# Query and key fills of one rotation part for 512 tokens, rotated once for two fills, with products in three slots

**Profile.** One profiled execution on the slowest core, in us unless ns is written; L12 is line 12 of the kernel. 1 busy time (PEld: TensorE's weight loads), 2 busy tenths in 40 slices (PEclk: granted clock), 3 DMA queues, 4 the chain that ended last, 5 costly groups with the idle time before them and its releaser, 6 DMA issues. The chain is left out here.

```text
span 2067.1 us, 47387 instructions
## 1 busy us (share of the span) xinstructions
PE 2002.2 (97%) x14400; PEld 1892.7 (92%) x14400; DVE 1641.2 (79%) x3849; ACT 1312.6 (63%) x3222; POOL 1095.0 (53%) x1072
## 2 busy tenths in 40 slices
PE   6989999999999999999999999999999999999778
PEld 6979999999999999999999999999999999998668
DVE  7877788888887878888888878788888888787675
ACT  5756666666666666666666666666666666666453
POOL 4475555655555555556555555555565555554043
PEclk9999999999999999999999999999999999999989
DMA  5752211111222111111321111113131111111053
GB/s 183 267 170 66 52 51 51 46 48 46 78 67 71 38 43 51 51 51 47 88 80 44 46 51 38 43 51 90 52 90 46 45 38 46 51 39 42 27 192 110
DMA packets 106106, 143.81 MB, mean 70 GB/s; under 512 B 10577, under 2 KB 71505, under 8 KB 105425
## 3 DMA queue, kind: packets, MB, share of 16 engines
q1 hardware_dynamic: 103248, 135.96, 22.9%
q10 hardware_dynamic: 2816, 7.34, 1.1%
HBM read 71.96 MB, written 20.97 MB: 45 GB/s over the span
## 5 line engine op out<-in xcount | busy, mean ns | idle before, releaser
L1157 ACT ACTIVATE probs<-ps_s,neg_max 128x512 f32<-128x512 f32 (+3 forms) x768 | 443.2, 586 | 248.3 <-DVE neg_max L1285 248.3
L1085 POOL TENSOR_TENSOR qk_lo<-qk_raw,qk_hi 128x512 fp32r<-128x512 f32 x256 | 327.8, 1291 | 456.9 <-ACT qk_hi L1141 456.8
L1164 ACT ACTIVATE pt_hi<-ps_s 128x512 fp32r<-128x512 f32 (+3 forms) x768 | 350.2, 495 | 323.5 <-PE ps_s L1452 320.5
L1292 DVE TENSOR_TENSOR pt_lo<-ps_s,pt_hi 128x512 fp32r<-128x512 f32 (+3 forms) x768 | 403.3, 553 | 174.0 <-ACT pt_hi L1164 168.0
L1452 PE MATMUL ps_s<-idn,probs 128*128 128x128 f32 x2304 | 339.3, 274 | 3.2 <-ACT probs L1157 3.1
L1444 PE MATMUL ps_s<-qk_hi 128*128 128x512 f32 (+3 forms) x768 | 284.5, 370 | 2.9 <-ACT v_raw L1130 1.9
L1452 PEld LDWEIGHTS ps_s<-idn,probs 128*128 128x128 f32 x2304 | 266.8, 140 | 17.6 <-ACT probs L1157 4.6
L1463 PE MATMUL ps_c<-pt_hi,v_hi 128*128 128x512 f32 (+3 forms) x768 | 264.8, 345 | 2.1 <-DVE pt_lo L1292 2.1
L1463 PE MATMUL ps_c<-pt_lo,v_hi 128*128 128x512 f32 (+3 forms) x768 | 265.9, 346 | 0.0
L1463 PE MATMUL ps_c<-pt_hi,v_lo 128*128 128x512 f32 (+3 forms) x768 | 265.1, 345 | 0.0
L1444 PE MATMUL ps_s<-qk_lo,qk_hi 128*128 128x512 f32 (+3 forms) x768 | 263.2, 343 | 0.0
(11 more groups left out here) (138 smaller groups left out, 5691.8 us busy)
## 6 DMA issues: line engine op xcount, KB each, us to landing
qk_raw<-rot SPq DMA_DIRECT2D x256, 128.0 KB, 2.3
qk_raw<-qk_raw SPq DMA_DIRECT2D x128, 128.0 KB, 2.2
raw_q<-in_L_attn_Wq_dram SPq DMA_DIRECT2D x33, 256.0 KB, 2.7
raw_k<-in_L_attn_Wk_dram SPq DMA_DIRECT2D x33, 256.0 KB, 2.5
raw_v<-in_L_attn_Wv_dram SPq DMA_DIRECT2D x32, 256.0 KB, 2.5
x<-x SPq DMA_DIRECT2D x16, 512.0 KB, 3.8
raw_o<-in_L_attn_Wo_dram SPq DMA_DIRECT2D x31, 256.0 KB, 2.7
ffn_gu_raw<-_L_ffn_gate_up_proj_dram SPq DMA_DIRECT2D x8, 512.0 KB, 7.4
```

What stands on the lines that cost most here:

```text
L1085: pool.tensor_tensor(qk_lo[:, kind, h, toks], qk_raw[:, kind, h, toks], f(qk_hi[:, kind, h, toks]), ALU.subtract).then_inc(qk_lo_done, 1)
L1157: act.activation(probs[:, s % 2, P * first_block(s, c):P * first_block(s, c) + k], ps_s[score_bank(ci)][:, 0:k], ACT.Exp, bias=neg_max[:, ...
L1164: act.activation(pt_hi[i // 4][:, first_block(s, c):first_block(s, c) + k // P, P * (i % 4):P * (i % 4) + P], ps_s[score_bank(ci)][:, 0:k] ...
L1292: dve.tensor_tensor(pt_lo[i // 4][:, at[0], at[1]], ps_s[score_bank(ci)][:, 0:k].rearrange("p (j q) -> p j q", q=P), f(pt_hi[i // 4][:, at ...
```

**Starting point.**

| what | before |
| --- | --- |
| time, median of 3 runs | 2067.31 us (2067.28 to 2068.54) |
| the profiled execution's own time | 2068.93 us |
| its span in the trace | 2067.1 us |
| TensorE (PE) busy | 2002.2 us, 97% |
| TensorE weight loads (PEld) busy | 1892.7 us, 92% |
| VectorE (DVE) busy | 1641.2 us, 79% |
| ScalarE (ACT) busy | 1312.6 us, 63% |
| GpSimd (POOL) busy | 1095.0 us, 53% |
| matmuls, over the whole kernel | 14400 |
| mean granted TensorE clock | 0.99 |

**Computes.**

```python
def _L0_attn_ref(x, Wq, Wk, Wv, Wo):                 # x is 4 x 1024 x 256
    H, HD = (16, 128)
    ...
    def _apply_rope(x, cos, sin):
        x1 = x[..., 0::2]
        x2 = x[..., 1::2]
        rx1 = x1 * cos - x2 * sin
        rx2 = x1 * sin + x2 * cos
        return jnp.stack([rx1, rx2], axis=-1).reshape(x.shape)
    ...
    q = split_heads(x @ Wq)
    k = split_heads(x @ Wk)
    v = split_heads(x @ Wv)
    q = _apply_rope(q, cos, sin)
    k = _apply_rope(k, cos, sin)
    scale = 1.0 / np.sqrt(HD)
    scores = jnp.einsum('bhqd,bhkd->bhqk', q, k) * scale
    ...                                               # causal mask
    attn = jax.nn.softmax(scores, axis=-1)
    ctx = jnp.einsum('bhqk,bhkd->bhqd', attn, v)
    ctx = ctx.transpose(0, 2, 1, 3).reshape(b, s, H * HD)
    return ctx @ Wo
...                                                   # _L0_ffn_ref: 4 experts, silu(gate) * up, down
x = x + 0.5 * _L0_ffn_ref(_layernorm(x, axis=-1), L0_ffn_gate_up_proj, L0_ffn_down_proj)
x = x + _L0_attn_ref(_layernorm(x, axis=-1), L0_attn_Wq, L0_attn_Wk, L0_attn_Wv, L0_attn_Wo)
x = x + 0.5 * _L0_ffn_ref(_layernorm(x, axis=-1), L0_ffn_gate_up_proj, L0_ffn_down_proj)
```

**Modification.** A query or key fill now makes one part (even or odd numbers of the rotation) for 512 tokens, with 6 matmuls of 512 columns in place of 12 of 256. The table `cs` is laid out to match. VectorE still does two multiplications of 512 columns after each fill, now into one of three slots of 4 KB each (a fourth place serves the first pair), and the products of a fill wait for the rotation that read its slot last. GpSimd rotates only after the second fill of two, with one subtraction and one addition of 512 columns each in place of two of each with 256. The small statistics of the feed-forward layers get a place of their own in SBUF, as the third slot takes their old one.

```diff
--- before.py
+++ after.py
@@ -61,8 +61,8 @@
 
 FFN_BYTES = {"gu_raw": 16384, "gu_hi": 16384, "gu_lo": 16384, "dn_raw": 8192, "dn_hi": 8192, "dn_lo": 8192, "x_in": 8192,
              "xn": 8192, "xt_hi": 8192, "xt_lo": 8192, "x_out": 8192, "xn_out": 8192, "xo_hi": 8192, "xo_lo": 8192,
-             "sig": 4096, "silu_g": 4096, "inner": 4096, "in_hi": 4096, "in_lo": 4096, "small": 2048, "idn": 512}
-OWN_BYTES = {"w_hi": 8192, "w_lo": 8192, "axt_hi": 8192, "axt_lo": 8192, "ax": 8192, "rot2": 4096, "msk": 2048, "asmall": 512}
+             "sig": 4096, "silu_g": 4096, "inner": 4096, "in_hi": 4096, "in_lo": 4096, "idn": 512}
+OWN_BYTES = {"w_hi": 8192, "w_lo": 8192, "axt_hi": 8192, "axt_lo": 8192, "ax": 8192, "rot2": 4096, "msk": 2048, "asmall": 512, "small": 2048}
 PLACES = {}
 for _name, _bytes in list(FFN_BYTES.items()) + list(OWN_BYTES.items()):
     PLACES[_name] = sum((FFN_BYTES | OWN_BYTES)[p] for p in PLACES)
@@ -335,8 +335,7 @@
                 if att and (k, e) in WEIGHT_LO:
                     ahead["weight_first"](WEIGHT_LO[k, e])
                 if att and is_last(k):
-                    for idx in (2 * e, 2 * e + 1):
-                        ahead["rotate"](0, idx)
+                    ahead["rotate"](0, e)
                 if late:
                     root_out(E * k + e - 1, (e - 1) % E)
 
@@ -797,6 +796,8 @@
     return max(c for c in range(-NCHUNK, ci) if score_bank(c) == score_bank(ci))
 
 
 QK_ORDER = [("q", 0), ("q", 1), ("k", 0), ("k", 1), ("q", 2), ("q", 3), ("k", 2), ("k", 3)]
 QKV_ORDER = QK_ORDER + [("v", 0), ("v", 1), ("v", 2), ("v", 3)]
 
@@ -845,10 +846,14 @@
     xt_hi = sb("xt_hi", [P, KT, S], "axt_hi", 0, F32R)
     xt_lo = sb("xt_lo", [P, KT, S], "axt_lo", 0, F32R)
     x = sb("x", [P, NT, D], "ax")
-    cs = sb("cs", [P, 4, 2, 256], "dn_raw")
+    cs = sb("cs", [P, 2, 2, CH], "dn_raw")
     msk = sb("msk", [P, CH], "msk")
-    prod_a = sb("prod_a", [P, 2, 2, 256], "xn")
-    prod_b = sb("prod_b", [P, 2, 2, 256], "xn", 4096)
+    prod = [sb(f"prod{slot}", [P, 2, CH], *at) for slot, at in enumerate((("xn", 0), ("xn", 4096), ("small", 0), ("ax", 0)))]
+    def prod_slot(m, idx):
+        return prod[3 if isinstance(m, int) and m == 0 and idx % 3 == 2 else idx % 3]
     rot2 = sb("rot2", [P, 2, CH], "rot2")
     qk_raw = sb("qk_raw", [P, 2, 2, S], "gu_raw")
     qk_hi = sb("qk_hi", [P, 2, 2, S], "gu_hi", 0, F32R)
@@ -962,7 +967,7 @@
         def shift(m, g):
 
 
-            sp.wait_ge(rot_done, 8 * m + 2 * g + 2)
+            sp.wait_ge(rot_done, 4 * m + g + 1)
             sp.sem_inc(sp_own, 1)
             kind, cols = g % 2, slice(CH * (g // 2), CH * (g // 2) + CH)
             sp.dma_start(qk_raw[HALF:P, kind, 1, cols], qk_raw[HALF:P, kind, 0, cols]).then_inc(parted, 16)
@@ -1060,24 +1065,22 @@
             pool.tensor_tensor(weight_view(w_lo[w], w), raw_view(w), weight_view(f(w_hi[w][:, :, :]), w),
                                ALU.subtract).then_inc(w_lo_done, 1)
 
-        def rotate(m, idx):
-            g = idx // 2
-            kind, t = "qk".index(QK_ORDER[idx][0]), QK_ORDER[idx][1]
-            cols = slice(256 * t, 256 * t + 256)
-            pool.wait_ge(prod_done, 8 * m + idx + 1)
-            if idx % 2 == 0 and not isinstance(m, int):
+        def rotate(m, g):
+            half, kind = divmod(g, 2)
+            cols = slice(CH * half, CH * half + CH)
+            even, odd = prod_slot(m, 2 * g), prod_slot(m, 2 * g + 1)
+            pool.wait_ge(prod_done, 8 * m + 2 * g + 2)
+            if not isinstance(m, int):
 
                 pool.wait_ge(qk_lo_done, QK_BEFORE + 8 * (m - 1) + g + 1)
-            if idx % 2 == 0:
-                before = 32 * (m + 1) if g >= 2 else 32 * m
-                if not (isinstance(before, int) and before == 0):
-                    pool.wait_ge(shifted[(g + 2) % 4], before)
-            pool.tensor_tensor(qk_raw[:, kind, 0, cols], prod_a[:, idx % 2, 0], prod_a[:, idx % 2, 1], ALU.subtract)
-            pool.tensor_tensor(rot2[:, g % 2, 256 * (t % 2):256 * (t % 2) + 256], prod_b[:, idx % 2, 0],
-                               prod_b[:, idx % 2, 1], ALU.add).then_inc(rot_done, 1)
+            before = 32 * (m + 1) if g >= 2 else 32 * m
+            if not (isinstance(before, int) and before == 0):
+                pool.wait_ge(shifted[(g + 2) % 4], before)
+            pool.tensor_tensor(qk_raw[:, kind, 0, cols], even[:, 0], odd[:, 0], ALU.subtract)
+            pool.tensor_tensor(rot2[:, g % 2], even[:, 1], odd[:, 1], ALU.add).then_inc(rot_done, 1)
 
         def qk_low(count, h, kind, half):
             toks = slice(CH * half, CH * half + CH)
@@ -1100,7 +1103,9 @@
                     if step == s and w == "o":
                         weight_lo(w, W_BEFORE + 4 * n + idx + 1, out_filled, 8 * n + 4 + OUT_FILLED_CREDIT)
                 if s in QKV_FILLS and QKV_FILLS[s][0] != "v" and kind_of_body != "final":
-                    rotate(n + 1, QK_ORDER.index(QKV_FILLS[s]))
+                    at = QK_ORDER.index(QKV_FILLS[s])
+                    if at % 2:
+                        rotate(n + 1, at // 2)
                 if s == 1:
                     v_low(n, 0)
                 if s == 5:
@@ -1134,7 +1139,7 @@
 
             g = 2 * half + kind
             toks = slice(CH * half, CH * half + CH)
-            act.wait_ge(rot_done, 8 * m + 2 * g + 2)
+            act.wait_ge(rot_done, 4 * m + g + 1)
             act.wait_ge(shifted[g], 32 * (m + 1))
             if n_scored is not None:
                 act.wait_ge(scored, n_scored)
@@ -1253,18 +1258,20 @@
                               ALU.mult).then_inc(q_scaled, 1)
 
         def products(m, idx):
-            kind, t = QK_ORDER[idx]
-            pair = fill_bank(kind, t, m)[:, :].rearrange("p (a n) -> p a n", a=2)
+            kind, at = QK_ORDER[idx]
+            half, part = divmod(at, 2)
+            filled = fill_bank(kind, at, m)
             dve.wait_ge(qk_filled, 8 * m + idx + 1)
             if isinstance(m, int) and idx == 0:
                 dve.wait_ge(rope_in, 16)
                 dve.sem_inc(dve_own, 1)
-            before = 8 * m + idx - 1
+            before = 4 * m + ((idx - 3) // 2 + 1 if idx >= 3 else 0 if idx < 2 else -1)
             if not (isinstance(before, int) and before <= 0):
 
                 dve.wait_ge(rot_done, before)
-            dve.tensor_tensor(prod_a[:, idx % 2], pair, cs[:, t], ALU.mult)
-            dve.tensor_tensor(prod_b[:, idx % 2], pair, cs[:, t, ::-1], ALU.mult).then_inc(prod_done, 1)
+            dve.tensor_tensor(prod_slot(m, idx)[:, 0], filled[:, :], cs[:, half, part], ALU.mult)
+            dve.tensor_tensor(prod_slot(m, idx)[:, 1], filled[:, :], cs[:, half, 1 - part], ALU.mult).then_inc(prod_done, 1)
 
         parts = [sum(len(chunks(r)) - 1 for r in range(s + 1)) for s in range(STEPS)]
 
@@ -1402,13 +1409,13 @@
                             n += 1
                 last.then_inc(v_filled, 1)
                 return
-            for two in range(2):
-                n = 0
-                for kt in range(KT):
-                    cols, toks = slice(P * two, P * two + P), slice(256 * idx, 256 * idx + 256)
-                    for w, a in passes(w_hi[kind][:, kt, cols], w_lo[kind][:, kt, cols], xt_hi[:, kt, toks], xt_lo[:, kt, toks]):
-                        last = pe.matmul(out[:, 256 * two:256 * two + 256], w, a, start=n == 0, stop=n == 5)
-                        n += 1
+            half, part = divmod(idx, 2)
+            cols, toks = slice(P * part, P * part + P), slice(CH * half, CH * half + CH)
+            n = 0
+            for kt in range(KT):
+                for w, a in passes(w_hi[kind][:, kt, cols], w_lo[kind][:, kt, cols], xt_hi[:, kt, toks], xt_lo[:, kt, toks]):
+                    last = pe.matmul(out[:, :], w, a, start=n == 0, stop=n == 5)
+                    n += 1
             last.then_inc(qk_filled, 1)
 
         def bank_free_alone(n, w):
@@ -1633,7 +1640,7 @@
     freqs = 1.0 / 10000.0 ** (np.arange(0, HD, 2, dtype=np.float32) / HD)
     ang = np.outer(np.arange(S, dtype=np.float32), freqs)
     table = np.stack([np.cos(ang), np.sin(ang)]).transpose(2, 0, 1)
-    table = table.reshape(HALF, 2, 4, 256).transpose(0, 2, 1, 3)
+    table = table.reshape(HALF, 2, 2, CH).transpose(0, 2, 1, 3)
     return {
         "rope": np.ascontiguousarray(np.concatenate([table, table]), dtype=np.float32),
         "mask": np.concatenate([np.zeros((P, CH - P), np.float32), np.triu(np.full((P, P), NEG, np.float32), 1)], axis=1),
```

**Predicted.** The prediction took TensorE's matmul pace to bound the kernel. 256 fills at 0.03 us save 7.7 us, less a tenth lost waiting for exponentials, giving 2060.3 us, range 2054 to 2068.

**Outcome.** Change in run time: -0.33%.

The changed kernel takes 2061.26 us (median of 8 runs, 2059.25 to 2065.43), the kernel before 2067.89 us beside it (8 runs, 2067.27 to 2070.24). The ratio is 0.9967, with a 95% interval of 0.9957 to 0.9977: faster by 6.6 us, 0.3%.

A forecast was written before the change was run, and what follows sets the result against it.

The forecast's parts named there:

- What bounds the kernel: Middle stretch: TensorE's matmuls cover all 1500 us at clock 1.00; VectorE is busy 1216.52 us, GpSimd 827.03 us.
- What a fill saves: Query and key fills on TensorE: six 512-column matmuls instead of twelve save 0.03 us a fill, 7.7 us in all.
- What is lost on the way: Where TensorE waits for the exponentials, a tenth of the 7.7 us saving is lost.
- The rotation that is just in time: On GpSimd, the rotation of the first two fills ends near 1061.4, just in time for fourth-fill products that began at 1061.38.
- The way to the other side: VectorE waits 0.5 us per pair for first rotation, reaching TensorE: 15.5 us against 7, about 2076 us; slower, chance 0.09.

**Why the prediction was right, and where its two errors met.**

The main cause of the measured gain, 2067.89 to 2061.26 us (ratio 0.9967, 0.9957 to 0.9977), is the pace of TensorE in the query and key fills: six matmuls of 512 columns take less time than twelve of 256. With the narrow matmuls put back and everything else left as changed, the kernel took 2069.02 us against 2068.4 us of the kernel before, ratio 1.0007 (0.9998 to 1.0016): all of the gain was gone. The prediction had this cause right. Two of its terms and one of its readings were wrong, and its closeness to the result is luck.

- **What bounds the kernel.** The prediction said TensorE, whose matmuls cover all of the 1500 us in the middle. Right for this change: the time followed that of a pair of heads on TensorE, 56.82 us before, 56.60 with the change, 56.82 with the narrow matmuls put back, and 31 pairs of 0.22 us make 6.8 us, which is the measured 6.6 us within its interval. (With only two slots for the products TensorE stood idle for 2.8 us in each pair, and that kernel followed VectorE's waits as well.) Halving the number of GpSimd's rotations took its busy time from 1095.0 to 1058.4 us and was worth nothing by itself, as the run with the narrow matmuls shows.
- **What a fill saves: too small.** The prediction read 0.04 us from one fill against one group of six wide matmuls, and took 0.03 after doubt about a slower group, 7.7 us in all. Over 244 fills the mean fell from 1.438 to 1.390 us, 0.048 each, which is 12.3 us for 256 fills. Single groups, read to 0.01 us, differ from each other by as much as the term itself, so they could not size it.
- **What is lost on the way: far too small.** It let a tenth be lost, 0.8 us. Of the 0.38 us that the fills of a pair save, 0.24 are given back at two places: 0.15 at the scores of step 6 and 0.09 at the context product of step 8, at both of which TensorE now waits for a low part that VectorE makes (a low part is what the rounded high part of a number leaves over). That is 31 x 0.24 = 7.4 us. (The matmuls behind a fill gave 0.08 us in a pair that the prediction had not counted, 2.5 us in all; 12.3 + 2.5 - 7.4 is 7.4 us, near the 6.6 measured.)
- **The rotation that is just in time: not quite.** This is the reading that failed, and most of the loss comes from it. The prediction put the end of the first rotation near 1061.4 us, set it against the start of the products of the fourth fill, 1061.38 us, and priced the difference at nothing. Both sides were off. The rotation starts where it did before, 13.8 us into the pair, and its two wider operations take 2.54 us and not 2.5, which in the prediction's own trace is 1061.48. With the 0.03 us from there to the start of the products, these come 0.13 us late against before; measured, it was 0.15 us (16.37 us into the pair in place of 16.22). And the old start of the products was that of a kernel with longer fills. With shorter ones VectorE was ready 0.15 us earlier in the pair, at 16.07 by the run in which the rotation was moved out of its way, and TensorE was due 0.2 us earlier at the scores of step 6, whose bank is held by a low part behind these products. So VectorE stood idle for 0.21 us in every pair, and 0.15 us of it reached TensorE. It takes both sides: with the narrow matmuls put back the products were just as late, at 16.38, and TensorE lost nothing. With the first rotation put ahead of the two low parts that GpSimd makes before it, the wait was gone, and the kernel took 2057.65 us, ratio to before 0.9947 (0.9934 to 0.9961): 5.2 us less than the 2062.86 us of the changed kernel beside it, where 31 x 0.15 = 4.7 us were expected.
- **The way to the other side.** The prediction gave as the strongest one a wait of 0.5 us in a pair that passes to TensorE whole. The mechanism exists, with 0.21 us in place of 0.5. What it had wrong is "whole": with only two slots VectorE waits 5.8 us in a pair, and a pair at full clock is 3.4 us longer. That kernel takes 2198.53 us, so the third slot, which gains nothing against before, is what keeps one rotation for two fills from being a loss.

So the forecast of 2060.3 us was near the 2061.26 us measured since the saving was underrated (7.7 against 12.3 us) and the loss too (0.8 against 7.4 us), and the two errors, with the 2.5 us that it had not counted, nearly cancelled. That is luck.

On the saving by itself, the Trainium skill, "TensorE: Matmul & The Clock Gate", section "Back-to-back issue gap", gives for an isolated matmul at full clock a gap of N / 2.4 + 2.5 ns for N columns. By that fixed 2.5 ns, six matmuls fewer in a fill would save an estimated 15 ns. The traces agree with the direction but not with the size: at a granted clock of 1.00 (2.4 GHz) a matmul of a fill took 1.438 / 12 = 120 ns before and 1.390 / 6 = 232 ns after, and the fill saved 48 ns, three times as much. The measurement decides.

The smaller loss, 0.09 us at step 8, is still there when the first rotation is moved. It too is a wait for VectorE: in the 1500 us of the middle stretch TensorE's weight load for the context product waits 26 times for a low part of VectorE, 4.4 us in all, with the change and with the rotation moved, and the same view lists no such wait before the change or with the narrow matmuls. Into the pair, as the median of 29, TensorE has finished the fill ahead of it at 29.62 us in place of 29.83, but VectorE's low part ends at 29.64 in place of 29.75. So TensorE, coming 0.21 us earlier, meets a VectorE that comes only 0.11 us earlier. No run took VectorE's work away there, so what its removal would give is not shown.

**What to carry to other kernels.**

Where TensorE is the bound, the same columns in fewer, wider matmuls are a gain that the starts in the timeline show, and it should be read as the mean over many groups, not from one. Where two times in the old trace are "just in time", work them out to the last digit that the saving has: here 0.1 us lay in the rounding, and the saving in a pair was 0.38 us. Then count what comes earlier with the faster engine and what does not. Slack that hid a delay (0.18 us with the narrow matmuls) goes with the faster engine, and the engine that was not sped up (here GpSimd, with low parts ahead of a rotation) becomes late by what the others gain. When such a wait appears, look first whether its releaser has work ahead of it that nobody needs yet; turning two items round was here worth 5 us, nearly as much as the change.

**What was not expected of the hardware.**

A fill of 3072 columns costs 48 ns less in six matmuls than in twelve, 8 ns for each matmul that goes, at a granted clock of 1.00 (2.4 GHz). Each matmul has a weight load of its own here (14400 of each before, 12864 of each after), so a matmul goes together with its weight load, and no run tells which of the two the 8 ns belong to.

And VectorE, idle for a fifth of its time, takes up only a part of a wait, and which part depends on when TensorE is due. Products that start 0.15 us later cost nothing with the narrow matmuls. With the wide ones VectorE stood idle for 0.21 us and TensorE lost 0.15 us. Waits of 5.8 us in a pair cost 3.4 us at a granted clock of 1.00, and 4.7 us in a pair in which it was 0.97.
